# Scaled norm, gin node stores from ScalarE, and one-hots compared with numbers in PSUM, in a four-layer graph network

**Trace summary.** One profiled execution on the slowest core, in us unless ns is written; L12 is line 12 of the kernel. 1 busy time (PEld: TensorE's weight loads), 2 busy tenths in 40 slices (PEclk: granted clock), 3 DMA queues, 4 the chain that ended last, 5 costly groups with the idle time before them and its releaser, 6 DMA issues. The chain is left out here.

```text
span 5915.5 us, 90836 instructions
## 1 busy us (share of the span) xinstructions
PE 3794.3 (64%) x17737; PEld 2756.8 (47%) x17737; DVE 4108.4 (69%) x12091; ACT 3391.6 (57%) x8743; POOL 4172.3 (71%) x4331
## 2 busy tenths in 40 slices
PE   5664599910018881002888799989989995666665
PEld 1110277710017771001555577767777774444443
DVE  9777699967753336786998766656656665676676
ACT  9783366632335553323888755556656664655655
POOL 0777677757777776777776477767767776777775
PEclk9655699965559995556999999999999997888887
DMA  0666699956668885666888698888879994454554
GB/s 6 204 203 209 194 303 300 302 189 206 205 222 310 308 310 193 209 202 234 318 314 315 253 317 318 318 296 316 317 262 323 318 320 149 153 166 154 158 161 133
DMA packets 387706, 1432.80 MB, mean 242 GB/s; under 512 B 100152, under 2 KB 157028, under 8 KB 281300
## 3 DMA queue, kind: packets, MB, share of 16 engines
q1 hardware_dynamic: 186116, 934.88, 43.7%
q0 software_dynamic: 201424, 496.26, 27.9%
HBM read 881.97 MB, written 569.72 MB: 245 GB/s over the span
## 5 line engine op out<-in xcount | busy, mean ns | idle before, releaser
L137 POOL DMA_INDIRECT gcn_e_rows<-z,dst_other x784 | 759.0, 968 | 290.9 <-issue 216.9
L1310 PE MATMUL hop_e_out_ps<-w_hop,hop_e_hT 128*128 128x260 f32 x3136 | 836.9, 390 | 0.0
L1590 PE MATMUL gcn_n_out_ps<-w_gcn,gcn_n_hT 128*128 128x256 f32 x3136 | 818.6, 384 | 0.0
L1127 ACT ACTIVATE gcn_e_run<-gcn_e_run_ps 128x256 f32<-128x256 f32 x784 | 301.0, 384 | 717.2 <-DVE gcn_e_run_ps L1100 686.3
L1194 PE MATMUL gcn_e_carry<-gcn_e_run,dst_fix 128*128 128x256 f32 x4 | 2.4, 714 | 1026.0 <-ACT gcn_e_run L1127 1026.0
L137 POOL DMA_INDIRECT gin_e_rows<-in_x,src_other x392 | 384.5, 981 | 271.4 <-POOLq L113 152.3
L1310 PEld LDWEIGHTS hop_e_out_ps<-w_hop,hop_e_hT 128*128 128x128 f32 x3136 | 541.2, 193 | 64.2 <-ACT hop_e_hT L1342 6.9
L1590 PEld LDWEIGHTS gcn_n_out_ps<-w_gcn,gcn_n_hT 128*128 128x128 f32 x3136 | 542.4, 193 | 42.8 <-issue 0.2
L1100 DVE SCALAR_TENSOR_TENSOR gcn_e_run_ps<-gcn_e_run_ps,gcn_e_flag,gcn_e_rows 128x256 f32<-128x256 f32 x784 | 386.2, 493 | 251.7 <-DMA gcn_e_rows<-z,dst_other 213.5
L2020 PE MATMUL gat_out_ps<-w_gat,gat_hT 128*128 128x260 f32 x1568 | 531.4, 472 | 3.7 <-ACT gat_XT L2048 3.6
L137 POOL DMA_INDIRECT gcn_n_A<-runs,dst_end x424 | 411.8, 971 | 136.6 <-issue 119.7
(11 more groups left out here) (371 smaller groups left out, 11320.3 us busy)
## 6 DMA issues: line engine op xcount, KB each, us to landing
gcn_n_X<-z SPq DMA_DIRECT2D x98, 1024.0 KB
runs<-gcn_e_run SPq DMA_DIRECT2D x96, 1024.0 KB
x<-gcn_n_O SPq DMA_DIRECT2D x49, 1040.0 KB
hop<-hop_e_made SPq DMA_DIRECT2D x49, 1040.0 KB
hop_e_first_made<-hop SPq DMA_DIRECT2D x49, 1040.0 KB
hops<-hop_e_made SPq DMA_DIRECT2D x49, 1040.0 KB
hop_n_X<-x SPq DMA_DIRECT2D x49, 1040.0 KB
z<-gin_n_O SPq DMA_DIRECT2D x49, 1024.0 KB
```

The costliest lines, as they stand in the source:

```text
L137: return e.indirect_dma_start(out=out, out_offset=None, in_=table, in_offset=bass.IndirectOffsetOnAxis(ap=index, axis=0))
L1127: e.activation(run[b][:, t, :], run_ps[t % RUNS][:, 0:D], ACT.Copy).then_inc(copied, 1)
L1310: last = e.matmul(out_ps[o][:, 0:WIDE], hT[t % RINGS][:, k, :], weight[:, k, :], start=(k == 0), stop=(k == KC - 1))
L1590: last = e.matmul(dst, hT[o][:, k, :], weight[:, k, :], start=(k == 0 and bias is None), stop=(k == KC - 1))
```

**Old kernel.**

| | before |
|---|---|
| median of three runs | 5919.99 us |
| the profiled execution's own time / its span | 5917.15 / 5915.5 us |
| busy over the span: PE, DVE, ACT, POOL | 64%, 69%, 57%, 71% |
| gin summing stage, 220 to 660 us: DVE, ACT, POOL busy; moved | 324.5, 275.5, 334.6 of 440 us; 210 GB/s |
| gin node stage, 740 to 1160 us | 382.3, 282.4, 320.3 of 420 us; 302 GB/s |
| gcn2 node stage, 2820 to 3330 us | 458.8, 419.9, 355.9 of 510 us; 315 GB/s |
| DMA share of these three stretches | 0.63, 1.02, 0.86 |

**Reference program.**

```python
def _layernorm(x, axis=-1, eps=1e-05):
    m = jnp.mean(x, axis=axis, keepdims=True)
    v = jnp.var(x, axis=axis, keepdims=True)
    return (x - m) / jnp.sqrt(v + eps)

# L0, GIN:  h = segment_sum(x[edge_col], edge_row) + x;  out = (h @ W1 + b1) @ W2 + b2
# L1, GCN twice, with a ReLU between; loops are added to the edges:
    h = x @ W
    deg = jax.ops.segment_sum(ones, dst, num_segments=n)
    dinv = jnp.where(deg > 0, jax.lax.rsqrt(deg), 0.0)
    norm = dinv[src] * dinv[dst]
    msgs = h[src] * norm[:, None]
    return jax.ops.segment_sum(msgs, dst, num_segments=n)
# L2: two sparse hops, concatenated with x, times W.   L3: attention over four heads.

    x = _layernorm(x + _L0_gnn_ref(x, src, dst, ...), axis=-1)
    x = _layernorm(x + _L1_gnn_ref(x, edge_index, ...), axis=-1)
    x = _layernorm(x + _L2_gnn_ref(x, src, dst, edge_weight, ...), axis=-1)
    x = _layernorm(x + _L3_gnn_ref(x, edge_index, ...), axis=-1)
```

**Modification.** In gcn2 the scaling by `dinv` on ScalarE is gone. The layer norm does not change when its row is multiplied by a positive number, if the epsilon is multiplied by the number's square: VectorE now adds `degree` times `Y` to the unscaled product, which is the row times `root`, and the variance takes epsilon from a table of `degree` times `EPS`. The copy of the index columns into the output rows moves from VectorE to ScalarE, and one copy of factors per group is dropped. In the gin node stage the stores are issued from ScalarE's queue, right behind the eighth norm of a group. In the gin summing stage the numbers 0 to 391 are copied once, as float32, into a PSUM bank, and the one-hots are compared with that copy instead of the float16 numbers in SBUF.

```diff
+        self.numbered = sem("numbered")
@@ hot_tile
-        e.tensor_scalar(self.hot_hi[t][:, :], self.c.iota_free[:, 0:P], self.lh[b][:, t, 0:1], None, ALU.is_equal)
-        e.tensor_scalar(self.hot_lo[t][:, :], self.c.iota_free[:, :], self.lh[b][:, t, 1:2], None,
+        e.tensor_scalar(self.hot_hi[t][:, :], self.numbers_ps[:, 0:P], self.lh[b][:, t, 0:1], None, ALU.is_equal)
+        e.tensor_scalar(self.hot_lo[t][:, :], self.numbers_ps[:, :], self.lh[b][:, t, 1:2], None,
                         ALU.is_equal).then_inc(self.first_hot, 1)
+
+    def numbers(self, e):
+        self.numbers_ps = self.at_ps[1][:, 0:self.s.T]
+        e.tensor_copy(self.numbers_ps, self.c.iota_free[:, :]).then_inc(self.numbered, 1)
+        e.wait_ge(self.numbered, 1)
@@ edge_phase, VectorE, first group
                         beside.split_vector(e, split_sems)
+                        beside.numbers(e)
@@ variance
+    if eps is not None:
+        return e.scalar_tensor_tensor(out=var, in0=var, scalar=1.0 / D, in1=eps, op0=ALU.mult, op1=ALU.add)
     return e.tensor_scalar(var, var, 1.0 / D, EPS, ALU.mult, ALU.add)
@@ node_phase
+    scalar_stores = kind == "gin"
...
+        def store(e, g, b):
+            if hop:
+                e.wait_ge(scored, g + 1)
+                e.dma_start(tile_rows(scores, g), head[b][:, 2, :, :]).then_inc(put_scores[b], 16)
+            e.wait_ge(normed, (g + 1) * G)
+            e.dma_start(tile_rows(out, g), O[b][:, :, 0:D] if hop else O[b][:, :, :]).then_inc(put[b], 16)
@@ SyncE
                     load(g, b, full)
                     late = back(g, b, 0, 3 * G)
-                    if late is not None:
-                        store(late[0], late[1])
+                    if late is not None and not scalar_stores:
+                        store(e, late[0], late[1])
...
-                for k in (3, 2, 1):
-                    store(NG - k, (NG - k) % R)
+                if not scalar_stores:
+                    for k in (3, 2, 1):
+                        store(e, NG - k, (NG - k) % R)
@@ ScalarE
                 def norm(g, b, t):
                     if t == 0:
                         e.wait_ge(factors, g + 1)
+                        if next_end is not None:
+                            e.activation(O[b][:, :, D:OW], cols(next_end, g).unsqueeze(2).broadcast_to([P, G, H]), ACT.Copy)
                     e.activation(O[b][:, t, 0:D], O[b][:, t, 0:D], ACT.Identity, scale=scale[b][:, t:t + 1],
                                  bias=shift[b][:, t:t + 1]).then_inc(normed, 1)
+                    if t == G - 1 and scalar_stores:
+                        store(e, g, b)
-                def halve(g, b, t):
-                    n = g * G + t
-                    e.wait_ge(multiplied, n + 1)
-                    e.wait_ge(factored, g + 1)
-                    e.activation(out_ps[t % RINGS][:, D:2 * D], out_ps[t % RINGS][:, 0:D], ACT.Copy,
-                                 scale=factor[b][:, 0, t:t + 1]).then_inc(halved, 1)
...
-                        if late is not None and kind == "gcn2":
-                            halve(*late)
@@ VectorE, copy_factors
-                    name = {"gin": "dinv", "gcn1": "dinv2", "gcn2": "dinv"}[kind]
+                    name = {"gin": "dinv", "gcn1": "dinv2", "gcn2": "degree"}[kind]
-                    if kind == "gcn2":
-                        e.tensor_copy(factor[b][:, 1, :], cols(tables["root"], g))
@@ VectorE, residual
-                    if t == 0 and next_end is not None:
-                        e.tensor_copy(O[b][:, :, D:OW], cols(next_end, g).unsqueeze(2).broadcast_to([P, G, H]))
                     e.wait_ge(multiplied, n + 1)
                     if kind == "gcn2":
-                        e.wait_ge(halved, n + 1)
                         e.scalar_tensor_tensor(out=O[b][:, t, 0:D], in0=Y[b][:, t, :],
-                                               scalar=factor[b][:, 1, t:t + 1], in1=out_ps[t % RINGS][:, D:2 * D],
+                                               scalar=factor[b][:, 0, t:t + 1], in1=ps,
                                                op0=ALU.mult, op1=ALU.add).then_inc(summed, 1)
@@ VectorE, ask
-                    variance(e, chained_from(g, [0]), stats[b], small[b]).then_inc(root_asked, 1)
+                    variance(e, chained_from(g, [0]), stats[b], small[b],
+                             cols(tables["eps"], g) if kind == "gcn2" else None).then_inc(root_asked, 1)
@@ VectorE, ahead of the groups
+                if kind == "gcn2":
+                    e.tensor_scalar(tables["eps"][:, :], tables["degree"][:, :], EPS, None, ALU.mult).then_inc(eps_made, 1)
+                    e.wait_ge(eps_made, 1)
```

More of the change, by code:

```diff
@@ L1420, in behind, with variance @@
         step(*back(s.NG, s.NG % R, t, lag))
-def variance(e, chained, stats, small):
+def variance(e, chained, stats, small, eps=None):
     mean2, diff, var = small[:, 0, :], small[:, 1, :], small[:, 2, :]
@@ L1487, in node_phase @@
             sem("factored"), sem("added"), sem("turned"), sem("copied"), sem("multiplied"), sem("summed"))
-        halved, measured, chain, root_asked, root_done, factors, normed = (
-            sem("halved"), sem("measured"), sem("chain"), sem("root_asked"), sem("root_done"),
-            sem("factors"), sem("normed"))
+        measured, chain, root_asked, root_done, factors, normed = (
+            sem("measured"), sem("chain"), sem("root_asked"), sem("root_done"), sem("factors"), sem("normed"))
+        eps_made = sem("eps_made") if kind == "gcn2" else None
         got = got_semaphores(sem)
@@ L1536, in load @@
                         e.dma_start(Y[b][:, :, :], tile_rows(y_in, g)).then_inc(loaded[b], 16)
[L1538 to L1544, removed]
                 def body(g, b, full=True):
@@ L1654, in _ @@
                 run_groups(e, s, body)
-                if kind in ("gcn1", "gcn2"):
-                    behind(s, KEEP, rectify if kind == "gcn1" else halve)
+                if kind == "gcn1":
+                    behind(s, KEEP, rectify)
                 if normed_out:
@@ L2192, in gnn_stack @@
                   "same": table("dst_same", F32), "present": table("dst_present", F32), "degree": table("degree", F32),
-                  "root": table("root", F32), "dinv": table("dinv", F32), "dinv2": table("dinv2", F32),
+                  "root": table("root", F32), "eps": table("eps", F32), "dinv": table("dinv", F32), "dinv2": table("dinv2", F32),
                   "fix_row": table("dst_fix_row", I32, [P, 1]), "fix": table("dst_fix", F32, [P, P])}
```

**Predicted.** Different engines were taken to pace the stages: VectorE the second GCN node stage, GpSimd the gin summing and gin node stages. Gains of 45 + 10 + 3 = 58 us gave 5862 us, between 5843 and 5888.

**Outcome.** Change in run time: -0.46%.

The kernel takes 5894.1 us (median of six runs, 5891.6 to 5899.6) against 5920.85 us before, measured beside it. The ratio is 0.9954, with a 95% interval of 0.9941 to 0.9967: 27 us faster, where 58 us were forecast. Of all executions told of here only one was in the chip's slower state, 8225.4 us with float32 numbers in SBUF, and it is left out of that kernel's time.

A forecast was written before the change was run, and what follows sets the result against it.

The forecast's parts named there:

- The second GCN node stage: Second GCN node stage: without the scaling copy's wait, 1.36 us instead of 1.48 over 392 tiles, 47 us, about 45 after fill and drain.
- The fear that transfers would hold the stage to 1.43 us a tile: Second GCN node stage: transfers hold it to 1.43 us a tile, giving 5885 us; no separate chance given.
- The summing stage: Gin summing stage: GpSimd sets the pace, VectorE's step grows from 0.78 to 1.0 us, still below 1.25; 10 us counted.
- GpSimd's gain of up to 13 us: Gin summing stage: if one-hot compares from SBUF stretch the gathers, reading PSUM removes it, up to 13 us.
- The drain: Gin summing stage: with the slower compares from PSUM, the drain grows by about 1 us.
- its strongest way to the other side: PSUM compares make VectorE pace gin summing at 1.40 us (45 us more), second GCN gains nothing: about 5960 us; slower 0.03.
- Its other half: Second GCN node stage, within the about 5960 us case: held at its present 315 GB/s, it gains nothing.
- Its milder form: Second GCN node stage: transfers hold it to 1.43 us a tile, kernel 5885 us; no separate chance given.
- the small effect: Gin summing stage: gathers every 1.286 us against 1.251 in the hop stage, some stretched up to 1.42, perhaps by SBUF compares.
- The gin node stage: Gin node stage: input loads freed from stores queued ahead, but GpSimd paces it and waits only 5 us: 3 us.

**Why the prediction was half right.**

The kernel was forecast at 5862 us, between 5843 and 5888, and took 5894.1: faster as forecast, by 27 us and not by 58. The cause of the miss is one part of the change. The one-hots of the gin summing stage, compared with float32 numbers in PSUM, made VectorE the pacer of that stage, where GpSimd had been, and cost it 44 us (570.1 us against 525.9). Put alone into the kernel before, this part made it 41 us slower (5961.9 against 5921.0 us); taken out of the changed kernel, it left a kernel of 5858.4 us, 36 us faster than the changed one, with a ratio of 0.9897 to the kernel before. The gain came from the gcn2 node stage (52 us) and the gin node stage (15 us).

**The second GCN node stage: right, somewhat small.** The forecast was that VectorE's residual add waited for a scaling copy which stood in ScalarE's order behind a copy of a tile one step earlier, that tiles would come every 1.36 us and not every 1.48, and that this was worth 45 us. The adds came every 1.358 us, where they had come every 1.489, and the stage gave 52 us. The idle time before the add fell from 44.2 us over the whole stage to 2.5, so most of the gain is this wait. The trace before puts it down to TensorE, but in its timeline the add starts 0.09 to 0.10 us after the scaling copy's end (3000.45 and 3000.55, 3003.16 and 3003.25). Two runs take rivals of this mechanism away. With a spare ScalarE copy at the place of the scaling, which VectorE doesn't wait for, ScalarE had its old load and the adds still came every 1.364 us. With the two small copies per group back on VectorE they also came every 1.364 us. What is left is the wait itself; it was not put back alone. The spare copy also works in SBUF alone, where the scaling read and wrote PSUM; whether that traffic had a share is not shown. The difference of 7 us is one of sizes: the adds' pace gave 51 us (0.131 us over 391 tiles) where 47 were forecast, and nothing was lost to fill and drain, for which 2 had been taken off. Half of the gain shows as drain. From the last gather's start to the next stage's first it was 60 us (3311.5 to 3371.6), because VectorE was a ring behind, and is 34 us (3317.4 to 3351.4). The fear that transfers would hold the stage to 1.43 us a tile did not come true: they ran at 340 GB/s, where 315 had been seen.

**The summing stage: the step that failed.** The forecast set VectorE's step at 1.0 us, below the 1.25 us at which GpSimd gathers, and so counted only GpSimd's gain of up to 13 us. Three things were wrong in it.

1. The step was mis-sized. It took 0.79 us, and takes 1.19. The wide compare's own time was nearly right (0.55 us forecast, 0.62 measured), but from its start to that of the next sum pass 0.53 us now and passed 0.23 before: the step grew by 0.30 there, and by another 0.10 because the narrow compare, which the forecast left alone, reads PSUM too and went from 0.244 to 0.343 us.
2. The work per group was left out. At the start of each group three small copies and their waits take 0.79 us, 0.10 us a tile. With it VectorE needs (8 times 1.187 us plus 0.79) over 8, or 1.29 us a tile, more than GpSimd's 1.25.
3. The slack was spent elsewhere. VectorE also does the one-off work of this stage: tables, prefixes and bias rows. While its steps took 0.79 us it caught up behind each piece; now it cannot. From its first wide compare to its last it takes 537.8 us (170.6 to 708.4). The 49 groups at 10.3 us are 504 of that; the other 34 are one-off work and the waits around it. GpSimd's pace had set 494.7 us for the same compares (169.5 to 664.2). Its last compare begins 44.2 us later than before (708.4 against 664.2), which is the stage's whole loss.

It took both, the longer step and what the forecast left out. With the supposed steps of 1.0 us, the same work per group and the same one-off work the sum is 465 us, and with steps of 1.187 us and nothing beside them it is also 465; either would have stayed below the 494.7 us of GpSimd's pace. The drain failed with the step. The forecast gave it 1 us more; from the last gather's start to the next stage's first it went from 23.3 us (658.7 to 682.0) to 53.9 (672.3 to 726.2), because VectorE was 36 us behind the last gather and not 5.5. So 31 of the 44 us are drain.

The forecast did name VectorE as the pacer of this stage as its strongest way to the other side, with 45 us for it, and 44 came. That the figures agree is partly luck: it supposed 1.40 us a tile, and VectorE's regular work is 1.29, with the one-off work on top. Its other half, a GCN stage that gains nothing, did not come. Its chance was small because a step of 1.0 us against 1.25 looked safe. Its milder form, 1.43 us a tile in the GCN stage, adds up to 5887 us by its own terms and not 5885, and the pace of the gathers, given as 1.286 us, is 1.285; neither matters here.

What was right there is the small effect. The gathers of that stage were stretched by compares that read SBUF: between 220 and 660 us they take 969 ns in the mean with float16 numbers in SBUF, 1003 with float32 numbers in SBUF, and 948 with the numbers in PSUM, where the stages without compares have medians of 946 to 947. The Trainium skill, "SBUF — State Buffer", section "Who interferes with whom", says that a VectorE instruction in a mode with two ports for one SBUF source and a GpSimd instruction shut each other out: the one that issues first holds the shared ports for its whole length. The three means agree with this, and so do the compares: from SBUF the wide one takes up to 0.54 us with float16 numbers (median 0.315) and up to 0.64 with float32 ones (0.417), from PSUM never more than 0.619 (0.618). But freeing GpSimd pays only while GpSimd is the pacer.

The size of the compares falls into steps. The wide one takes 0.315 us from float16 in SBUF, 0.417 from float32 in SBUF and 0.618 from float32 in PSUM, in medians: 0.10 us for the width and 0.20 for the place. The narrow one takes 0.244, 0.276 and 0.343. The Trainium skill, "VectorE: DVE Perf Modes", section "The perf-mode tier table (the rule you actually need)", gives `tensor_scalar` four times the plain rate for bf16 in SBUF and twice for fp32 in SBUF, and, under "Why PSUM operands drop a tier", the plain rate for fp32 with an operand in PSUM. By that page's clock of 0.96 GHz (section "Specifications") 392 elements are 0.10, 0.20 and 0.41 us at these rates (float16 taken as bf16, which is as wide), an estimate from that page, and the differences measured here, 0.10 and 0.20 us, agree.

**The gin node stage: undersized, for a reason that carries over.** The forecast read the 5 us that GpSimd waited and counted 3 us. The stage gave 15. Before, SyncE issued each input load behind a store that waited for its group's norms; VectorE waited 26 us for input rows between 740 and 1160 us. Now it waits for none there, and waits 26 us for gathered rows instead: it keeps up with GpSimd. The ring of 32 tiles hid the waits for input rows from GpSimd but not from the end: VectorE's last residual add began 26.8 us after the last gather's start (1210.6 less 1183.8), and begins 11.6 us after it now (1239.5 less 1227.9). The gathers take 502 us from first to last in both kernels, so the whole 15 us are drain (39.7 us before, 25.2 now). With the stores alone back on SyncE the wait for input rows was 23.6 us again and the drain 42 us, and the kernel took 5913.6 us, about 19 us more than the changed one.

**What to carry to other kernels.**

Before an engine is given slower instructions because it "has room", add up all that it does in a group, the copies and waits at its start and the one-off work beside it too, and take steps from start to start, not the duration of one instruction: here the room was 1.25 against a supposed 1.0 us a tile, and the true need was 1.29, with 34 us of one-off work on top. A wait that a deep ring hides from the pacing engine is not free; it comes back as drain at the stage's end, so read the distance from the last gather to the last add as well. And where one engine's result passes through another that works in order, look at what stands ahead of it in that order: the wait lay there, and not in the load.

**What the runs showed of the hardware.**

- One compare of 128 by 392 numbers takes 0.315, 0.417 or 0.618 us on VectorE, by whether its source is float16 in SBUF, float32 in SBUF or float32 in PSUM. Take from each the 0.10, 0.20 or 0.41 us of the estimate above, and 0.21 us are left in all three; with 128 columns (0.033, 0.067, 0.133 us by the same estimate) the same 0.21 us are left of 0.244, 0.276 and 0.343. Float16 numbers in PSUM were not tried.
- Numbers in float32 in SBUF are the worse neighbours: the gathers beside them took 1003 ns in the mean and up to 1790, against 969 and up to 1417 beside float16 ones in the kernel before, and 964 and up to 1653 in the changed kernel with float16. The kernel took 5867.7 us with them and 5858.4 with float16 ones.
- VectorE's instructions overlap: where nothing is waited for, the wide compare of 0.62 us from PSUM is followed by the next instruction after 0.53 us, and the narrow one of 0.34 us after 0.26. Durations of single instructions add up to more than the step.
- The transfers of the gcn2 stage went from 315 to 340 GB/s, with the DMA share at 0.93, and between 2820 and 3300 us VectorE waited 8.9 us for the loads of the GIN layer's rows.
